# Attention layers of a four-stage megakernel: each stage of a unit placed one step further ahead, the inverse norms moved to GpSimd

**Profile.** How to read it: one execution, slowest core, us unless ns; L and a number is a source line. 1 busy time by engine, 2 the same in 40 slices (tenths; PEclk the granted TensorE clock), 3 DMA queues, 4 the chain that set the end, 5 groups by cost and what they waited for, 6 DMA issues and landing times. The chain is left out here.

```text
span 2164.8 us, 30944 instructions
## 1 busy us (share of the span) xinstructions
PE 1486.0 (69%) x9867; PEld 950.5 (44%) x9931; DVE 1216.3 (56%) x3172; ACT 992.6 (46%) x2106; POOL 718.5 (33%) x738
## 2 busy tenths in 40 slices
PE   3478782667786777786677786641788788854485
PEld 1244441445464455564455564430343344323374
DVE  5788865555655555655555655415655555542274
ACT  5555535445655555655555555514322222223252
POOL 1578783222222222222222222203222221225465
PEclk9577765788988888988888988865787777855698
DMA  1000002010100100100000100006000000000320
GB/s 45 1 1 1 1 1 81 18 23 19 23 17 15 23 21 19 23 17 15 23 21 18 23 17 16 20 5 207 5 5 5 5 5 0 0 0 35 99 66 17
DMA packets 44998, 51.73 MB, mean 24 GB/s; under 512 B 21025, under 2 KB 32163, under 8 KB 44722
## 3 DMA queue, kind: packets, MB, share of 16 engines
q1 hardware_dynamic: 42066, 43.53, 7.6%
q0 software_dynamic: 2784, 6.35, 0.9%
HBM read 17.15 MB, written 11.97 MB: 13 GB/s over the span
## 5 line engine op out<-in xcount | busy, mean ns | idle before, releaser
L943 ACT ACTIVATE a_prob<-a_psS,a_nmax,a_rc 128x128 f32<-128x128 f32 x512 | 193.4, 465 | 171.1 <-DVE a_nmax L1109 170.9
L1038 POOL TENSOR_TENSOR a_qr<-a_cq,a_sq_rot 128x512 f32<-128x512 f32 x64 | 81.4, 1271 | 479.4 <-DVE a_sq_rot L1081 479.4
L770 PE MATMUL a_psA<-s_wqkv,a_hT 128*128 128x512 f32 x384 | 184.8, 618 | 1.4 <-ACT a_hT L975 1.4
L1116 DVE RECIPROCAL a_rinv<-a_psA 128x8 f32<-128x8 f32 x64 | 13.3, 207 | 259.7 <-PE a_psA L828 259.7
L844 PE MATMUL a_psT<-con_sb,a_fn 128*128 128x128 f32 x64 | 17.8, 434 | 164.9 <-DVE a_fn L1138 164.9
L950 ACT COPY a_probT<-a_psS 128x512 f32<-128x512 f32 x128 | 76.7, 600 | 113.1 <-PE a_psS L805 113.1
L1107 DVE TENSOR_REDUCE a_mraw<-a_psS 128x4 f32<-128x512 f32 x128 | 88.5, 692 | 59.4 <-PE a_psS L788 59.4
L1495 POOL TENSOR_TENSOR s_Cdec<-s_dec,s_xc 64x512 f32<-64x512 f32 x32 | 42.6, 1330 | 222.4 <-ACT s_dec L1463 222.4
L427 POOL TENSOR_TENSOR s_root<-s_ss,con_sb 128x4 f32<-128x4 f32 x104 | 104.7, 1007 | 30.7 <-DVE s_ss L384 27.4
L859 PE MATMUL a_psT<-a_fnT,s_up 128*128 128x512 f32 x192 | 96.9, 630 | 25.1 <-DVE a_hid L1146 24.2
L520 PE MATMUL s_psY<-s_hC,con_sb 128*128 128x320 f32 x208 | 110.7, 638 | 0.0
(11 more groups left out here) (278 smaller groups left out, 4107.5 us busy)
## 6 DMA issues: line engine op xcount, KB each, us to landing
a_v_skew<-a_v SPq DMA_DIRECT2D x112, 130.0 KB, 2.3
by_expert<-s_pad SPq DMA_DIRECT2D x1, 5050.5 KB, 30.0
e_blk<-by_expert SPq DMA_DIRECT2D x39, 129.5 KB, 2.1
s_wts<-ew SPq DMA_DIRECT2D x8, 515.0 KB, 8.6
a_ft<-y_tok SPq DMA_DIRECT2D x16, 128.0 KB
s_xin<-xn_tok SPq DMA_DIRECT2D x8, 256.0 KB, 2.3
a_ft<-y_tok SPq DMA_DIRECT2D x16, 127.0 KB
s_wqkv<-wqkv SPq DMA_DIRECT2D x1, 1536.0 KB, 7.9
```

What stands on the lines that cost most here:

```text
L770: pe.matmul(psA[:, i, :], h, w["wqkv"][:, layer(n), i, :], start=True, stop=True).then_inc(sem, 1)
L943: last = act.activation(prob[:, r, p, :], psS[:, r, p * P:(p + 1) * P], ACT.Exp, bias=nmax[:, r, p:p + 1], scale=rc[:, k % 2, h:h + 1])
L1038: pool.tensor_tensor(qr[:, :], cq[:, :], sq_rot[:, :], ALU.add).then_inc(S.qr, 1)
```

**Timings so far.**

- device time, median of 3 runs: 2166.6 us (2166.07 to 2167.12)
- the profiled execution's own time: 2166.59 us
- its span: 2164.8 us
- TensorE (PE) busy: 1486.0 us, 69%
- VectorE (DVE) busy: 1216.3 us, 56%
- ScalarE (ACT) busy: 992.6 us, 46%
- GpSimd (POOL) busy: 718.5 us, 33%
- mean granted TensorE clock: 0.793 of full speed

**Reference program.**

```python
def _layer(x, wqkv, qs, ksc, wo, lg, lb, w1, b1, w2, b2):
    h = shift_token(x)
    q, k, v = split(h @ wqkv)          # 8 heads of 64
    q = l2norm(q) * qs                 # t / clip(norm(t), 1e-12)
    k = l2norm(k) * ksc
    q, k = rotary_xpos(q, k)
    x = x + local_attention(q, k, v) @ wo   # window 64, looks one window back
    h = shift_token(x)
    h = (h - mu) / sqrt(var + 1e-05) * lg + lb
    a, g = split(h @ w1 + b1)
    return x + (a * gelu(g, approximate=False)) @ w2 + b2
```

**Change tried.** Every engine's queue is rewritten as one loop over k from -3. In the iteration of unit k, TensorE now transposes the probabilities of k, computes scores(k+1), outputs(k), the transposes of q and k of unit k+2, and project(k+3). The normed tokens are transposed at the end of j = 1, behind the projection. The other engines follow the same order. The inverse norms become one power of -0.5 on GpSimd after a clip of the sums of squares on VectorE; their buffer has four places in place of two. The semaphore of the outputs is split by bank. Lines that are taken out of the old loops are shown in the kernel above and left out here.

```diff
-TINY = 1e-30
+TINY = 1e-24
+AHEAD = 3
...
-        ss, rr, rc = sb("ss", [P, 2 * HEADS]), sb("rr", [P, 2 * HEADS]), sb("rc", [P, 2, 2 * HEADS])
+        ss, rc = sb("ss", [P, 2 * HEADS]), sb("rc", [P, 4, 2 * HEADS])
...
             def project(k):
                 n, j = divmod(k, TILES)
                 pe.wait_ge(S.hT, n + 1)
-                at_least(pe, S.o, k - 1)
+                at_least(pe, S.o, k - 2)
+                at_least(pe, S.rot_q, k)
+                at_least(pe, S.sq_q, k)
+                at_least(pe, S.rot_k, k)
+                at_least(pe, S.sq_k, k)
                 at_least(pe, S.v, k)
...
             def transpose_qk(k):
-                for bank, src, made, sem in ((0, qr, S.qr, S.qt), (1, krn, S.krn, S.kt)):
+                n, j = divmod(k - 2, TILES)
+                if j == 0 and is_turn(n - 2):
+                    pe.wait_ge(S.z_ffn, n - 1)
+                if j == 2 and is_turn(n - 1):
+                    chunk_taken(n - 1, 0)
+                if j == 3 and is_turn(n - 1):
+                    chunk_taken(n - 1, 2)
+                for bank, src, made, taken, sem in ((0, qr, S.qr, S.qT, S.qt), (1, krn, S.krn, S.kT, S.kt)):
                     pe.wait_ge(made, k + 1)
+                    at_least(pe, taken, k)
...
             def outputs(k):
                 n, j = divmod(k, TILES)
+                pe.wait_ge(S.v, k + 1)
+                pe.wait_ge(skew[j], (n + 1) * (32 if j else 16))
+                ahead = min(k + 3, UNITS)
                 for r in range(2):
                     pe.wait_ge(PT[r], k + 1)
...
+                    for sem in ((S.rot_q, S.sq_q), (S.rot_k, S.sq_k))[r]:
+                        pe.wait_ge(sem, ahead)
                     for p in range(PAIRS):
                         for half in range(2):
                             q = half * WINDOW
                             last = pe.matmul(psA[q:q + WINDOW, r, p * DV:(p + 1) * DV], probT[:, r, p, q:q + WINDOW],
                                              (v_skew, v)[half][:, j, 2 * p + r, :], start=True, stop=True, skip_group_check=True)
-                last.then_inc(S.av, 1)
+                    last.then_inc(av[r], 1)
...
-            def body(n, j):
-                k = n * TILES + j
+            for k in range(-AHEAD, UNITS + 2 * TILES):
+                n, j = divmod(k, TILES)
                 if is_unit(k):
-                    scores(k)
-                if is_unit(k + 1):
-                    project(k + 1)
+                    transpose_probabilities(k, 0)
+                    transpose_probabilities(k, 1)
                 if is_unit(k - 1):
                     transpose_output(k - 1)
                 if j == 0 and is_turn(n - 2):
                     down(n - 2)
+                if j == 1 and is_turn(n + 1):
+                    transpose_z(n + 1)
                 if j == 2 and is_turn(n - 1):
                     up_chunk(n - 1, 0)
                 if j == 3 and is_turn(n - 1):
                     up_chunk(n - 1, 2)
+                if is_unit(k + 1):
+                    scores(k + 1)
                 if is_unit(k):
-                    transpose_probabilities(k, 0)
+                    outputs(k)
+                if is_unit(k + 2):
+                    transpose_qk(k + 2)
                 if j == 0 and is_turn(n - 1):
                     project_out(n - 1)
+                if j == 2 and is_turn(n - 1):
+                    up_chunk(n - 1, 1)
+                if is_unit(k + 3):
+                    project(k + 3)
                 if j == 1 and is_turn(n - 1):
                     transpose_normed(n - 1)
...
-            def body(n, j):
-                k = n * TILES + j
+            load_ln_exp(nc, act)
+            for k in range(-AHEAD, UNITS + TILES):
+                n, j = divmod(k, TILES)
                 if is_unit(k):
-                    exponentials(k, 0)
-                if is_unit(k + 1):
-                    squares(k + 1)
+                    copy_probabilities(k, 0)
+                    copy_probabilities(k, 1)
                 if is_unit(k - 1):
                     copy_output(k - 1)
-                if is_unit(k):
-                    exponentials(k, 1)
+                if j == 1 and is_turn(n + 1):
+                    copy_z(n + 1)
                 if j == 2 and is_turn(n - 1):
                     gate_chunk(n - 1, 0)
                 if j == 3 and is_turn(n - 1):
                     gate_chunk(n - 1, 2)
-                if is_unit(k):
-                    copy_probabilities(k, 0)
                 if is_unit(k + 1):
-                    inverse_norms(k + 1)
-                if is_unit(k):
-                    copy_probabilities(k, 1)
+                    exponentials(k + 1, 0)
+                    exponentials(k + 1, 1)
+                if is_unit(k + 2):
+                    copy_qk(k + 2)
+                if j == 2 and is_turn(n - 1):
+                    gate_chunk(n - 1, 1)
+                if is_unit(k + 3):
+                    squares(k + 3)
                 if j == 1 and is_turn(n - 1):
                     scale_normed(n - 1)
...
                 if j == 3 and is_turn(n - 1):
                     gelu(n - 1)
...
                 pool.wait_ge(S.clip, k + 1)
+                at_least(pool, ex[0], k - 3)
+                at_least(pool, ex[1], k - 3)
+                step(pool, pool.tensor_tensor(rc[:, k % 4, :], ss[:, :], con["mhalf"][:, 0:2 * HEADS], ALU.pow), S.rn, k + 1)
                 at_least(pool, S.kt, k)
-                pool.tensor_tensor(heads(krn[:, :]), heads(ck[:, :]), spread(rc[:, k % 2, HEADS:2 * HEADS], 2, DH),
+                pool.tensor_tensor(heads(krn[:, :]), heads(ck[:, :]), spread(rc[:, k % 4, HEADS:2 * HEADS], 2, DH),
                                    ALU.mult).then_inc(S.krn, 1)
...
             def clip(k):
...
+                dve.wait_ge(S.ss_q, k + 1)
+                dve.wait_ge(S.ss_k, k + 1)
+                dve.tensor_scalar(ss[:, :], ss[:, :], TINY, None, ALU.max).then_inc(S.clip, 1)
...
-            def body(n, j):
-                k = n * TILES + j
-                if is_unit(k):
-                    row_max(k, 0)
-                    row_max(k, 1)
+            dve.wait_ge(w["S"].tab, LAYERS)
+            for k in range(-AHEAD, UNITS + 2 * TILES):
+                n, j = divmod(k, TILES)
                 if j == 0 and is_turn(n - 2):
                     apply_gates(n - 2)
...
                     add_to_z(n - 2, GATE, S.down, S.z_ffn)
                 if j == 2 and is_turn(n - 1):
                     value_chunk(n - 1, 0)
                 if j == 3 and is_turn(n - 1):
                     value_chunk(n - 1, 2)
                 if is_unit(k + 1):
-                    clip(k + 1)
+                    row_max(k + 1, 0)
+                if is_unit(k):
+                    normalise_output(k)
+                if is_unit(k + 1):
+                    row_max(k + 1, 1)
+                if j == 1 and is_turn(n - 1):
+                    statistics(n - 1)
                 if j == 0 and is_turn(n - 1):
                     add_to_z(n - 1, psF[:, 0, :], S.wo, S.z_att)
                 if j == 2 and is_turn(n - 1):
                     value_chunk(n - 1, 1)
...
+                if is_unit(k + 3):
+                    rotate(k + 3, 0)
+                    copy_v(k + 3)
+                    rotate(k + 3, 1)
+                if j == 1 and is_turn(n - 1):
+                    norm(n - 1)
+                if is_unit(k + 3):
+                    sum_squares(k + 3, 1)
+                    sum_squares(k + 3, 0)
+                    clip(k + 3)
```

More of the change, by code:

```diff
@@ L647, in stage1_load @@
     ident16 = sb("ident16", [P, P], BF16)
-    tiny = sb("tiny", [P, 1])
     loads = ((base, "rot_base"), (gain, "qk_gain"), (mask_f, "mask"), (wqkv, "wqkv"), (wo, "wo"), (w2, "w2"), (b2, "b2"), (up, "up"))
@@ L655, in stage1_load @@
     return dict(S=S, wqkv=wqkv, wo=wo, w2=w2, b2=b2, up=up, base=base, gain=gain, tab=tab, mask_f=mask_f, mask=mask,
-                ident16=ident16, tiny=tiny, loads=len(loads))
+                ident16=ident16, loads=len(loads))
 def at_least(eng, sem, count):
@@ L676, in stage1 @@
         pb = lambda n, k: ctx.enter_context(nc.psum_tensor(f"a1_{n}", [P, k, 512], F32))
-        S = semaphores(nc, ctx, "a1", "own zT hT_half hT proj_q proj_k proj_v sq_q sq_k rot_q rot_k ss_q ss_k ln rn clip qr kr krn "
-                       "qt kt qT kT v sim0 sim1 mraw max0 max1 exp0 exp1 pt0 pt1 PT0 PT1 av rinv o ot oT wo z_att shift fst fvar "
+        S = semaphores(nc, ctx, "a1", "own zT hT_half hT proj_q proj_k proj_v sq_q sq_k rot_q rot_k ss_q ss_k clip rn qr kr krn "
+                       "qt kt qT kT v sim0 sim1 mraw max0 max1 exp0 exp1 pt0 pt1 PT0 PT1 av0 av1 rinv o ot oT wo z_att shift fst fvar "
                        "frs fn fnt fnT up gate value gelu hid down z_ffn b2 skew0 skew1 skew2 skew3")
@@ L706, in _ @@
                 dve.memset(v_skew[0:WINDOW, 0, :, :], 0.0).then_inc(P_, 1)
```

(123 more changed lines are left out.)

**Effect.** Run time went up by 0.53%.

The changed kernel takes 2178.0 us (median of 5 runs, 2176.57 to 2180.19) against 2166.6 us (median of 5, 2166.07 to 2168.30): ratio 1.0053, 95% interval 1.0038 to 1.0067. It is slower by some 11 us, where 2035 us was forecast. The profiled execution has a span of 2178.4 us, 13.6 more than before.

What follows compares the result with a forecast made beforehand. It took the 64.0 us turn to be bound by TensorE's work plus the waits its order exposes. A gain of 8 to 9 us per turn, 136 us over 16 turns, less a few for fill and drain, gave 2035 us (1990 to 2095).

Steps and rivals of the forecast that it cites:

- The transposes of the normed tokens, placed behind a projection, wait 4 us in place of 10: TensorE, last in the unit: some 12 us of work covers a chain of about 16 us, leaving about 4 us of wait.
- the 9.3 us of the shift: Token shift, asked for at 839.46 and used at 848.81; with 6.7 us from statistics to transposes, a chain of about 16 us.
- About 2 us of the other waits close: TensorE, per turn: the further lead of the new order closes about 2 us of waits other than for normed tokens.
- The feared wait: TensorE, every unit: scores of k+1 need both 0.61 us copies out of the same banks, perhaps 0.5 us more.
- The GpSimd power is off the path, one unit ahead: Inverse norms on GpSimd: the power, made one unit ahead, is off the path; no cost was put on it.
- The low clock behind the long wait mostly goes: TensorE, unit with the normalisation: granted clock 0.71 against 0.95 should mostly recover, 1.5 to 2 us of matmul time.
- The way to the other side: the ring holds every unit up by 2.5 us, 2190 us: Tighter ring of banks (scores, maxima, exponentials, transposes, copies) delays units some 2.5 us, near 2190 us; slower: 0.05.
- A few us for fill and drain: Start and end of the kernel: a longer fill and drain takes a few us off the 136 us gain.
- The sum, 8 to 9 us per turn: Per turn of four units: 6 + 2 - 4 x 0.5, plus about 2 us; times 16 turns 136 us.

**Why the prediction was wrong.**

The forecast was 2035 us (1990 to 2095), a gain of some 130 us; the change made the kernel 11 us slower. **Main cause: the new order exchanged TensorE's waits instead of removing them, and the slow power on GpSimd lengthened the fill.** TensorE waited 203 us before and 209 us after in the same 800 us, and a turn of four units took 64.5 and 64.3 us, where a gain of 8 to 9 us per turn was forecast. What is left is the fill (and 2.3 us at the end): the first residual sum came 13.9 us later, and with the inverse norms put back on ScalarE alone it came 16.3 us earlier again (447.6 us, before the change 450.0) and the kernel took 2156.4 us. With that edit, the middle up chunk behind the projection, and Gelu and down projection moved to where their results are ready, the new order took 2007.7 us, 53.6 us a turn.

- *The transposes of the normed tokens, placed behind a projection, wait 4 us in place of 10.* Right in kind, short in size: 6.0 us. What lay ahead of them took 12.7 us (859.07 to 871.8; 2.5 of it were waits) for the 12 forecast, but the chain took 18.7 us (end of the residual sum at 859.07 to transposes at 877.80) and not 16. Some of that was misread: the 9.3 us of the shift were counted from the second of its three transfers, and from the first (838.76, at the end of the residual sum) the chain had been 16.8 us before. The rest is new: from residual sum to statistics it takes 11.3 us where it had taken 10.1, and the norm on VectorE 2.05 us where it had taken 1.44.
- *About 2 us of the other waits close, against 0.5 us per unit for scores that follow the copies of the probabilities.* This step failed, and it carries most of the miss: over twelve turns the other waits grew from 83.6 to 136.6 us, some 4.4 us more per turn in place of 2 less. The feared wait didn't show. Three others did, for results that the old order had left time for: 3.8 us of the down projection for the gated product, because it moved ahead of scores and projection (two pieces of work that used to cover Gelu and product); 3.5 us of the middle up chunk for the copies of q and k, which ScalarE makes only after both sets of exponentials; 3.2 us per turn of the transposes of k for the scaled k, which follows the power on GpSimd. Placing the chunk behind the projection, and nothing else, brought 54.3 us.
- *The GpSimd power is off the path, one unit ahead.* Failed, and no row had been read for it. For 16 columns it takes 2.91 us, against 0.43 us for Ln and Exp on ScalarE in the kernel that had them back (0.215 and 0.216; before the change 0.31 and 0.22). A power of 4 columns, for the token normalisation, takes 1.0 us, and it stood in the kernel before too (1.02 us, once in each of the sixteen turns). By these two sizes the width costs: (2.91 - 1.0) / 12 = 0.16 us per column, an estimate. In the first turn, which has no feed-forward, TensorE waits for the scaled k 25.9 us in seven waits where it had waited 9.7; with Ln and Exp back, 8.4.
- *The low clock behind the long wait mostly goes.* Hardly: the granted clock rose from 0.87 to 0.89 over twelve turns, and TensorE was busy 591.0 us in place of 596.1, 0.4 us less per turn where 1.5 to 2 was put. One of the new waits has a slow stretch of its own behind it: the down projection's matmuls took 4.18 us behind 3.79 us of idling, and 2.84 us once the wait was gone. Behind the wait of 3.52 us of the middle up chunk the clock stayed at 1.00. With the three waits out it is 0.94 over thirteen turns. Behind the wait of 6.04 us for the normed tokens the granted clock is 0.50, 1.2 of 2.4 GHz, for the 2.6 us that follow. The Trainium skill ("TensorE: Matmul & The Clock Gate", What's actually happening) gives the idle engine half of its 2.4 GHz; the trace agrees, by that stretch of 0.50.
- *The way to the other side: the ring holds every unit up by 2.5 us, 2190 us.* The time came near this, but by luck and not by this mechanism: where no feed-forward is in the way, units became shorter. In the first turn, before any feed-forward, the mask matmuls of successive units start at 400.34, 414.39, 427.58 and 440.43 us before (13.4 us each) and at 406.59, 418.82, 428.29 and 440.81 us after (11.4 us each). In the turns with feed-forward the pieces of it and the power took this back: a turn took 64.3 us, and 53.6 us (13.4 per unit) with the three edits.
- *A few us for fill and drain.* It was 13.9 us by the first sum and 2.3 us after the last, and this term decided the sign.
- *The sum, 8 to 9 us per turn.* Its terms as written give 7.5 to 8, so at most 128 us for 16 turns and not 136. That slip is small beside the miss: 0.2 us per turn was measured.

The Gelu by itself was not the cause of the down projection's wait. Put ahead of the exponentials it made the kernel slower by 17 us: in VectorE's queue the product with it stood behind work that waits for ScalarE's squares, and these now came later. Nor was the down projection's place alone enough: with it and the Gelu moved but the power left on GpSimd it took 2170.1 us, and a wait of 3.88 us for the scaled k stood where the 3.8 us had been. The Trainium skill ("PSUM — Partial Sum Buffer", Engine vs sequencer instructions) says that the queues of ScalarE, VectorE and GpSimd are strictly first in, first out; by that rule the traces agree: finished at 842.65 us, the early Gelu lay unused until 851.05, behind others' work in VectorE's queue.

Left open: the split of the remaining wait for the normed tokens (5.2 us in the best kernel) between transfer and VectorE's order; the norm ahead of the rotations wasn't tried. The new order with the inverse norms and the up chunk put right, but Gelu and down projection left in place, wasn't tried either, so how the 170 us divide among the three edits is not shown.

**What to carry to other kernels.**

When an order of work is moved ahead, list for each piece in the queue what it waits for in the new order, and what work stands between the two on every engine; a wait that was invisible (Gelu and its product, behind some 4 us of scores and projection, 890.98 to 895.2) is a cost as soon as its cover moves. Waits hide one another, so their gains need not add, and one may not show alone: three edits won 170 us together and 84 apart, and moving Gelu and down projection won 8 by itself. Price an operation that changes engine from a row of the same operation on the new engine, with its width.

**What the runs showed of the hardware.**

- A power on GpSimd over 128 x 16 elements takes 2.91 us, over 128 x 4 takes 1.0 us; Ln and Exp on ScalarE over 128 x 16 take 0.215 us each (0.31 for the Ln with a bias tile, before the change).
- One power in each turn with feed-forward took 4.30 us (from 845.02) where VectorE multiplied two operands in SBUF from 844.80 to 846.55 us. With Gelu and down projection moved, GpSimd's product that makes the scaled k took 2.01 us in place of 1.04 (from 847.78) beside the same multiplication (847.13 to 848.89). The Trainium skill ("SBUF — State Buffer", Who interferes with whom) says that a VectorE instruction with two SBUF inputs contends with a GpSimd one that reads SBUF. The direction agrees with it.
- A wait of TensorE did not always cost it its clock: behind 3.79 us of idling the granted clock was 0.87 for 2.0 us and 0.50 for the next 2.2 us, behind 6.04 us it was 0.50 for 2.6 us, and behind 3.52 us it was 1.00 in the 1.8 us that followed.
- A table load of ScalarE takes 1.28 us in every row. The Trainium skill ("ScalarE: Activation LUTs", What ACT_TABLE_LOAD costs) has about 1283 ns for it.
